# Full attention layer: the second projection half and the values of a slot change places on PE

## Chip, cores and metric

One core of a Trainium2 chip (trn2) runs the whole program in one launch. The metric is the device time of the execution in microseconds, as the median of several runs. Engines are named as in the profile: PE (TensorE) multiplies matrices into PSUM, PEld is its weight load, DVE is VectorE, ACT is ScalarE, POOL is GpSimd, and SP issues most of the DMAs.

## What is computed

Six layers run one after another on x, 8 batches of 512 tokens with 256 features: expert feed-forward, decay attention, expert feed-forward, causal attention, full attention, causal attention. Every layer takes the layernorm of x and adds its result to x. The change lies in the fifth, full attention with 16 heads of 16 features:

```python
def _L1_attn_ref(x, wq, bq, wk, bk, wv, bv, wo, bo):
    q = (x @ wq.T + bq).reshape(B, S, H, Hd).transpose(0, 2, 1, 3)
    k = (x @ wk.T + bk).reshape(B, S, H, Hd).transpose(0, 2, 1, 3)
    v = (x @ wv.T + bv).reshape(B, S, H, Hd).transpose(0, 2, 1, 3)
    scores = jnp.einsum('bhqd,bhkd->bhqk', q, k) / jnp.sqrt(jnp.asarray(Hd, x.dtype))
    weights = jax.nn.softmax(scores, axis=-1)
    out = jnp.einsum('bhqk,bhkd->bhqd', weights, v)
    return out.transpose(0, 2, 1, 3).reshape(B, S, D) @ wo.T + bo
...
x = x + _L1_attn_ref(_layernorm(x, axis=-1), ...)
```

## The kernel before

The three attention layers run as one pipeline, `attention`, over 24 items (three layers of 8 batches): items 0 to 7 are causal, 8 to 15 full, 16 to 23 causal. The loop runs over *hosts* i. The host is the item whose scores and values are computed in that part of the loop; beside it the same slots do preparatory work for items i + 1, i + 2 and i + 3, and finishing work for item i - 1. A host has four groups a of four heads, and each group is cut into steps s: four steps if the host is full, three if it is causal. One pair (a, s) is a *slot*; a full host has 16 of them, (0,0) to (3,3). A causal host's slots go through other branches of PE's loop.

In each slot of a full host PE does, in an order written out by hand (L1189 to L1204):

- `scores` (L1099): four heads side by side in tiles of 32 rows, 512 columns each, into PSUM banks 0 to 3. ACT takes the exponential of all four banks in one instruction (L1260). The next slot's scores wait for that (`exp_done`), since the banks are single.
- `project(i, half, 0)` and `project(i, half, 1)`: the two accumulating parts (KC = 2 chunks of the contraction) of one half of a projection into bank 7 with the full 128x128 array, fp32. These are called first half and second half of a slot in this document. `use_of` says what they belong to: slots (0,0) to (1,3) queries and keys of item i + 2 (L1153), (2,0) to (2,3) values of item i + 1 (L1157), (3,0) to (3,3) the output projection of item i - 1 (L1163). One use of bank 7 takes two slots, an even and an odd one. The last matmul of the odd slot signals `ring_full`, and a reader on ACT or DVE empties the bank and signals `ring_read`, for which the first half of the next use waits on PE.
- `rows(.., 0)` and `rows(.., 1)`: row tiles (L1115, and L1121 for the mask of a causal item), bf16 scores of item i + 2 in tiles of 64 rows into banks 4 and 5. DVE takes row maxima of them (L1280, L1274). Those banks are single too: each group of row tiles waits until DVE has reduced the one before (`row_read`).
- `values_before` (L1138): the values of the *previous* slot's quad of heads, four heads side by side in 32-column tiles, fp32, accumulated over a group's steps in bank 6. They wait for the exponential of that quad. ACT copies bank 6 out in the slot (a, 1) that follows a group's last values (L1235), and the exponential two quads on waits for them (`pv_done`).
- Before slots (0,0) and (3,0), `turn_x` (L1086): four transposes of the normalised x into bank 7, which wait for the reader of bank 7's use before.
- In slot (3,1) alone, the *turned* slot, a transpose of the row maxima (`turn_rows`, L1172) stands behind the first half, and DVE copies it (L1351). There the second half stands before the first row tiles. All other 15 slots have the first row tiles before it.

DVE's order in a slot of a full host is: reduce the first row tiles, then `other_work`, then reduce the second row tiles. `other_work` contains, among others, the readers of bank 7 that lie on DVE. In slots (2,1) and (2,3) it waits for `ring_full` of that very slot and adds the bias of the values while it writes them to SBUF (L1306, two instructions; L1303, copies, where the item is causal). In slots (3,1) and (3,3) it waits likewise and adds the output projection to x (L1316). The readers for queries and keys are on ACT (L1247, L1249) in the slot after the use is complete, (0,2), (1,0), (1,2), (2,0), in front of that slot's exponential; DVE only then rounds the copy to bf16 (L1291).

Where the item i + 2 is causal (hosts 14 and 15) it has 20 groups of row tiles instead of 32, with a mask behind them, and some of the places for row tiles stay empty: in host 15 the first ones of slots (0,0) to (1,1).

Of the kernel before, what the change touches and what calls it, by code (L numbers as in the profile page):

```python
# [38 lines left out]
def macaron_kernel(nc, x_in, dec_wqkv, dec_wout, dec_param, ffn_w, ffn_scale, ffn_masks, ffn_router,  # L39
# [3 lines left out]
    with ctx:  # L43
# [880 lines left out]
        def attention(name, kinds):  # L924
# [3 lines left out]
            def exists(j):  # L928
                return 0 <= j < NI
# [4 lines left out]
            def causal(j):  # L934
                return kinds[j // NBATCH] if exists(j) else True

            def steps(j):
                return 3 if causal(j) else 4

            def slots():  # L940
                return [(i, a, s) for i in HOSTS for a in range(NG) for s in range(steps(i))]
# [41 lines left out]
            def rows_at(i, a, s, place):  # L983
                per = ROW_PLACES[steps(i)]
                if place >= per[a][s]:
                    return range(0)
                at, cut = sum(map(sum, per[:a])) + sum(per[a][:s]) + place, LAST_AT[steps(i)] + 1
                first, end = rows_done(i - 1), rows_done(i)
                middle = entries_before(i + 2) if i >= -1 else 0
                if at < cut:  # L990
                    return range(first + (middle - first) * at // cut, first + (middle - first) * (at + 1) // cut)
                at, cut = at - cut, sum(map(sum, per)) - cut
                return range(middle + (end - middle) * at // cut, middle + (end - middle) * (at + 1) // cut)

            def turned_at(i, a, s):
                return i + 1 if (a, s) == TURN_AT[steps(i)] and exists(i + 1) else None
# [6 lines left out]
            def use_of(i, half):  # L1003
                kind, n, j = (("qk", half // 2, i + 2), ("qk", half // 2, i + 2), ("v", half // 2 - 4, i + 1),
                              ("out", half // 2 - 6, i - 1))[half // 4]
                return (kind, n, j) if exists(j) else None
# [22 lines left out]
            def group_before(i, a):  # L1029
                return (i, a - 1) if a else (i - 1, NG - 1)  # L1030
# [4 lines left out]
            with Semaphores(name) as sem, ExitStack() as bc:  # L1035
# [18 lines left out]
                def xnT_of(j):  # L1054
                    return xnT_odd if j % 2 else xnT
# [25 lines left out]
                def _(pe):  # L1081
# [21 lines left out]
                    def row_tiles(no):  # L1103
                        j, a, tiles = entry(no)
                        if no == entries_before(j):
                            pe.wait_ge(wide_landed[j % 2], landed(256, j))
                        if no > 0:
                            pe.wait_ge(row_read, no)
                        if no == entries_before(j) and j > 0:
                            pe.wait_ge(turn_read, j)  # L1110
                        for i2, tt, at in tiles:
                            w = P * (tt + 1) if causal(j) else T
                            for c in range(KC):
                                half = slice(64 * c, 64 * c + 64)
                                last = pe.matmul(pb[:, 4 + c, at:at + w], q64[half, j % 2, 2 * a + i2, tt * P:(tt + 1) * P],  # L1115
                                                 k64[half, j % 2, 2 * a + i2, 0:w], start=True, stop=not causal(j))
                            if causal(j):
                                for part in range(2):
                                    for c in range(KC):
                                        half = slice(64 * c, 64 * c + 64)  # L1120
                                        last = pe.matmul(pb[:, 4 + c, at + w - P:at + w], ident64[half, part, :],  # L1121
                                                         mask64[half, part, :], start=False, stop=part == 1)
                        last.then_inc(row_full, 1)
# [18 lines left out]
                    def project(i, half, part):  # L1142
                        if use_of(i, half) is None:
                            return
                        kind, n, j = use_of(i, half)
                        step = half % 2
                        w, w_out = (wcau, wcau_out) if causal(j) else (wfull, wfull_out)
                        if step == 0 and part == 0:
                            pe.wait_ge(ring_read, use_no[kind, n, j])
                        if kind == "qk":  # L1150
                            c, is_k = n // 2, n % 2
                            cols = slice(256 * step, 256 * step + 256)
                            last = pe.matmul(pb[:, 7, cols], w[:, part, is_k, c * P:(c + 1) * P],  # L1153
                                             xnT_of(j)[:, part, cols], start=part == 0, stop=part == 1)
                        elif kind == "v":
                            tt = 2 * n + step
                            last = pe.matmul(pb[:, 7, step * C:(step + 1) * C], xnT_of(j)[:, part, tt * P:(tt + 1) * P],  # L1157
                                             w[:, part, 2, :], start=part == 0, stop=part == 1)
                        else:
                            tt = 2 * n + step  # L1160
                            if n == 0 and step == 0:
                                pe.wait_ge(o_ready[part], j + 1)
                            last = pe.matmul(pb[:, 7, step * C:(step + 1) * C], o_t[:, part, tt * P:(tt + 1) * P],  # L1163
                                             w_out[:, part, :], start=part == 0, stop=part == 1)
                        if step == 1 and part == 1:
                            last.then_inc(ring_full, 1)
# [7 lines left out]
                    def rows(i, a, s, place):  # L1174
                        for no in rows_at(i, a, s, place):
                            row_tiles(no)

                    def values_before(i, a, s):
                        if s > 0:
                            if exists(i):  # L1180
                                values(i, a, s - 1)
                        else:
                            i, a = group_before(i, a)
                            if exists(i):
                                values(i, a, steps(i) - 1)
# [3 lines left out]
                    for i, a, s in slots():  # L1189
                        if turn_x_at(i, a, s):  # L1190
                            turn_x(*turn_x_at(i, a, s))
                        if exists(i):
                            scores(i, a, s)
                        if steps(i) == 4:
                            project(i, 4 * a + s, 0)
                            if turned_at(i, a, s) is not None:
                                turn_rows(i, a, s)
                                project(i, 4 * a + s, 1)
                                rows(i, a, s, 0)
                            else:  # L1200
                                rows(i, a, s, 0)
                                project(i, 4 * a + s, 1)
                            values_before(i, a, s)
                            rows(i, a, s, 1)  # L1204
                        elif s == 0:
                            rows(i, a, s, 0)
                            project(i, 4 * a, 0)
                            project(i, 4 * a, 1)
                            values_before(i, a, s)
                            turn_rows(i, a, s)  # L1210
                            rows(i, a, s, 1)
                        elif s == 1:
                            if a == NG - 1:
                                rows(i, a, s, 0)
                            project(i, 4 * a + 1, 0)
                            project(i, 4 * a + 1, 1)
                            rows(i, a, s, 1 if a == NG - 1 else 0)
                            values_before(i, a, s)
                        else:
                            rows(i, a, s, 0)  # L1220
                            for half in (4 * a + 2, 4 * a + 3):
                                project(i, half, 0)
                                project(i, half, 1)
                            rows(i, a, s, 1)
                            values_before(i, a, s)
# [338 lines left out]
```

## Time and profile before

| | us |
|---|---|
| median of 3 runs | 2053.93 |
| lowest and highest of them | 2051.66, 2054.9 |
| the profiled execution | 2058.92 |
| its span, first to last instruction | 2056.9 |
| busy in the span: PE | 1742.6 |
| DVE | 1245.6 |
| ACT | 832.7 |
| POOL | 756.6 |

The times in the rows below are from the profiled execution, counted from the start of its span. A line of the timeline is one instruction or several of one kind, with the start, the busy time, the engine, the line of the kernel, what is written and read, their number, and in brackets how long the engine was idle before and what ended the wait. "128*32 128x512" is the shape of the weights and of the moving operand. Weight loads (PEld) run ahead of the matmuls (PE) that use them, and the matmuls' ends are modelled. So the length of a group on PE is best read from its first weight load to the first weight load of the next group. PE's wait for a semaphore stands in the trace as idle time before a weight load, but the engine named there can be one that had been done for long.

### The profile page before, as it was taken

How to read it: one execution, taken by the hardware profiler on the slowest of the kernel's cores; microseconds unless marked ns; L12 is line 12 of the kernel's file. 1: busy time of each engine (PE TensorE's matmuls, PEld its weight loads, DVE VectorE, ACT ScalarE, POOL GpSimd, SP SyncE). 2: the span in 40 equal slices, each digit the busy share in tenths (PEclk: the TensorE clock that was granted, in tenths of full speed). 3: DMA queues.
4: the chain of work that ended last, by engine and by line, in shares of the span. 5: the costliest groups of instructions: out<-in, count | busy, mean ns of one | idle time of the engine just before them, and what ended most of it. 6: DMA issues, size and time to landing. Idle time of an engine off the chain costs nothing.

```text
span 2056.9 us, 34004 instructions
## 1 busy us (share of the span) xinstructions
PE 1742.6 (85%) x13352; PEld 872.2 (42%) x13352; DVE 1245.6 (61%) x2046; ACT 832.7 (40%) x842; POOL 756.6 (37%) x789
## 2 busy tenths in 40 slices
PE   5076799745836989999988999999999999999986
PEld 3065455424723444555533333333333355555442
DVE  5733688452336556666766777777776567776630
ACT  5022222241300344445533555555555544544442
POOL 4735163242322355444433221222311144444433
PEclk8589799867967889999999999999999999999985
DMA  9568020014865465556543344334533356666611
GB/s 380 187 176 198 0 29 13 0 53 146 232 81 73 60 93 85 78 87 89 89 73 54 64 73 74 59 60 70 76 70 59 63 85 95 100 98 98 96 44 42
DMA packets 154062, 185.21 MB, mean 90 GB/s; under 512 B 22769, under 2 KB 124593, under 8 KB 151857
## 3 DMA queue, kind: packets, MB, share of 16 engines
q1 hardware_dynamic: 141616, 166.13, 42.2%
q0 software_dynamic: 12288, 16.92, 4.3%
q8 instruction: 107, 1.75, 0.4%
q14 instruction: 51, 0.41, 0.1%
HBM read 67.05 MB, written 38.86 MB: 51 GB/s over the span
## 4 chain that ended last, share of the span: by engine, by line
PE 56%; DVE 5%; DMA 3%; POOL 3%; issue 2%; SPq 1%; DVEq 1%; ACT 1%; POOLq 0%
PE pb L1099 14%; PE pb L1138 12%; PE pb L1115 9%; PE pb L1153 8%; PE pb L1157 5%; PE pb L1163 4%; DVE wdec L1280 4%; PE pb L1121 2%; DMA work<-recips 2%; PE pb L1086 1%; DVEq L128 1%; SPq L1423 1%; POOL x_sb L671 1%; ACT work L1260 1%; POOL work L1405 1%
## 5 line engine op out<-in xcount | busy, mean ns | idle before, releaser
L1280 DVE TENSOR_REDUCE wdec<-pb 128x2 f32<-128x1024 f32 (+2 forms) x640 | 635.7, 1010 | 321.9 <-PE pb L1121 175.4
L1260 ACT ACTIVATE work<-pb 128x2048 f32<-128x2048 f32 x320 | 546.0, 1706 | 469.5 <-PE pb L1099 469.5
L1099 PE MATMUL pb<-arena 17*128 17x512 f32 (+3 forms) x3072 | 351.6, 543 | 4.4 <-ACT work L1260 3.9
L1138 PE MATMUL pb<-work 128*32 128x512 f32 (+3 forms) x3072 | 326.0, 513 | 11.1 <-POOL work L1405 10.8
L1115 PE MATMUL pb<-arena 64*128 64x512 bf16 (+3 forms) x1536 | 252.9, 338 | 66.1 <-DVE wdec L1280 51.3
L1405 POOL TENSOR_SCALAR_AFFINE_SELECT work<-work 128x512 f32<-128x512 f32 x256 | 163.1, 655 | 339.3 <-ACT work L1260 339.3
L1394 POOL TENSOR_TENSOR work<-work 128x512 bf16<-128x512 f32 x96 | 114.2, 1189 | 357.2 <-DVE work L1291 357.2
L1115 PEld LDWEIGHTS pb<-arena 64*128 64x128 bf16 x1536 | 75.1, 94 | 351.1 <-DVE wdec L1280 234.3
L1099 PEld LDWEIGHTS pb<-arena 17*128 17x128 f32 x3072 | 131.0, 190 | 132.5 <-issue 63.7
L671 POOL DMA_INDIRECT x_sb<-result_dram,slot_of x64 | 102.8, 1607 | 119.3 <-DMA result_dram<-work 102.1
L1121 PE MATMUL pb<-mask,ident 64*128 64x128 bf16 x2048 | 142.5, 222 | 0.0
L1274 DVE TENSOR_REDUCE wdec<-pb 128x4 f32<-128x1024 f32 x64 | 78.5, 1227 | 97.8 <-PE pb L1121 97.7
L594 PE MATMUL pb<-arena,work 128*128 x512 | 136.1, 391 | 0.0
L1373 POOL TENSOR_TENSOR work<-work 128x512 f32<-128x512 f32 x48 | 61.9, 1289 | 193.3 <-DMA work<-recips 193.2
L624 DVE SCALAR_TENSOR_TENSOR work<-pb,work,scale_b 128x256 f32<-128x256 f32 x128 | 61.9, 484 | 102.2 <-PE pb L594 102.2
L1138 PEld LDWEIGHTS pb<-work 128*32 128x32 f32 x3072 | 68.8, 111 | 123.1 <-issue 99.5
L562 ACT ACTIVATE work<-pb 128x256 f32<-128x256 f32 x128 | 49.1, 384 | 174.5 <-PE pb L573 173.7
L573 PE MATMUL pb<-ident,work 128*128 128x128 f32 x256 | 52.0, 288 | 71.9 <-DMA work<-sorted_dram 69.8
L1121 PEld LDWEIGHTS pb<-mask,ident 64*128 64x128 bf16 x2048 | 97.8, 97 | 27.4 <-issue 3.6
L271 POOL DMA_INDIRECT sorted_dram<-work,slot_of x64 | 73.2, 1144 | 62.5 <-DVEq L394 44.9
L594 PEld LDWEIGHTS pb<-arena,work 128*128 128x128 f32 x512 | 89.7, 195 | 8.9
L795 PE MATMUL pb<-xnT,wdec 128*128 128x512 f32 x192 | 92.0, 626 | 1.1 <-ACT xnT L760 1.1
(183 smaller groups left out, 2124.4 us busy)
## 6 DMA issues: line engine op xcount, KB each, us to landing
arena<-work SPq DMA_DIRECT2D x576, 128.0 KB, 4.7
work<-recips SPq DMA_DIRECT2D x96, 256.0 KB
work<-sorted_dram SPq DMA_DIRECT2D x64, 260.0 KB, 3.2
result_dram<-work SPq DMA_DIRECT2D x64, 256.0 KB, 2.6
sorted_dram<-work SPq DMA_DIRECT2D x1, 8320.0 KB, 27.5
arena<-in_ffn_masks SPq DMA_DIRECT2D x8, 1024.0 KB, 30.0
x_sb<-in_x_in SPq DMA_DIRECT2D x8, 512.0 KB, 8.4
out_x<-x_sb SPq DMA_DIRECT2D x8, 512.0 KB, 3.7
```

Source lines behind the costliest of these rows:

```text
L594: last = pe.matmul(pb[:, 4 + n % 4, 0:C], tilesT[:, n % 4, k, :], arena[:, bass.ds(w0 + k * C, C)], start=(k == 0), stop=(k == KC - 1))
L671: pool.indirect_dma_start(x_sb[:, t, :], None, result_dram[0:tiles * P, :], bass.IndirectOffsetOnAxis(ap=slot_of[:, t:t + 1], axis=0), bou ...
L1099: last = pe.matmul(pb[:, h, at:at + T - q0], k4[rows, i % 2, a, c * P:(c + 1) * P], q4[rows, i % 2, a, q0:T], start=True, stop=True)
L1115: last = pe.matmul(pb[:, 4 + c, at:at + w], q64[half, j % 2, 2 * a + i2, tt * P:(tt + 1) * P], k64[half, j % 2, 2 * a + i2, 0:w], start=Tr ...
L1121: last = pe.matmul(pb[:, 4 + c, at + w - P:at + w], ident64[half, part, :], mask64[half, part, :], start=False, stop=part == 1)
L1138: last = pe.matmul(pb[32 * h:32 * h + 32, 6, q0:T], v_aug[:, i % 2, c, a % 2, e, :], probs[:, n % 2, h, at:at + T - q0], start=s == 0, sto ...
L1153: last = pe.matmul(pb[:, 7, cols], w[:, part, is_k, c * P:(c + 1) * P], xnT_of(j)[:, part, cols], start=part == 0, stop=part == 1)
L1157: last = pe.matmul(pb[:, 7, step * C:(step + 1) * C], xnT_of(j)[:, part, tt * P:(tt + 1) * P], w[:, part, 2, :], start=part == 0, stop=par ...
L1260: act.activation(probs[:, n % 2, :, 0:w], pb[:, 0:G, 0:w], ACT.Exp, scale=HD ** -0.5).then_inc(exp_done, 1)
L1280: last = dve.tensor_reduce(row_cols[:, :, i2, 4 * g + tt], pb[:, 4:6, at:at + w], AX_X, ALU.max)
L1394: pool.tensor_tensor(mid[:, n, :], qk_at(j, n), hi[:, n, :], ALU.subtract).then_inc(mid_done, 1)
L1405: pool.affine_select(out=tri, in_=tri, compare_op=ALU.is_ge, fill=0.0, base=0, pattern=[[0, G], [1, P]], channel_multiplier=-1).then_inc(s ...
```

## The change

In slots of a full host that are not turned, the values of the previous quad are issued right behind the first row tiles, and the second half of the projection comes after them, before the second row tiles. In the turned slot the order stays: second half, first row tiles, values, second row tiles. Causal hosts are untouched. No instruction is added or dropped, and the orders on ACT, DVE, POOL and SP stay as they are.

```diff
@@ -1199,8 +1199,10 @@
                                 rows(i, a, s, 0)
                             else:
                                 rows(i, a, s, 0)
+                                values_before(i, a, s)
                                 project(i, 4 * a + s, 1)
-                            values_before(i, a, s)
+                            if turned_at(i, a, s) is not None:
+                                values_before(i, a, s)
                             rows(i, a, s, 1)
                         elif s == 0:
                             rows(i, a, s, 0)
```

## Rows read from the trace of the kernel before

**Rows 1.** The page, busy time by engine, share of the span and number of instructions.

```profile
PE 1742.6 (85%) x13352; PEld 872.2 (42%) x13352; DVE 1245.6 (61%) x2046; ACT 832.7 (40%) x842; POOL 756.6 (37%) x789
```

**Rows 2.** Busy times: stretch, length, PE, PEld, DVE, ACT, POOL, PEclk, DMA; hosts 9 to 14.

```profile
1186.20:1578.70 392.50, 390.13 (x2405) 127.90 (x2404) 284.80 (x351) 215.20 (x156) 92.47 (x86) 1.00 0.42 67
```

**Rows 3.** Timeline, one ordinary slot of a full host, weight loads of its groups.

```profile
1405.78 0.31 PEld L1099 LDWEIGHTS pb<-arena 17*128 17x128 f32 x8 [0.23 <-issue]
...
1406.85 0.30 PEld L1153 LDWEIGHTS pb<-xnT,wfull 128*128 128x128 f32 x2 [0.76 <-issue]
...
1407.48 0.10 PEld L1115 LDWEIGHTS pb<-arena 64*128 64x128 bf16 x2 [0.33 <-DVE wdec L1280]
...
1407.80 0.30 PEld L1153 LDWEIGHTS pb<-xnT,wfull 128*128 128x128 f32 x2 [0.23 <-issue]
...
1408.43 0.16 PEld L1138 LDWEIGHTS pb<-work 128*32 128x32 f32 x8 [0.33 <-issue]
...
1409.42 0.10 PEld L1115 LDWEIGHTS pb<-arena 64*128 64x128 bf16 x2 [0.84 <-DVE wdec L1280]
...
1409.75 0.31 PEld L1099 LDWEIGHTS pb<-arena 17*128 17x128 f32 x8 [0.23 <-issue]
```

**Rows 4.** Timeline, the turned slot (3,1) of host 13.

```profile
1501.11 0.27 PE L1172 MATMUL pb<-ident,wdec 128*64 128x128 f32 x1
...
1501.42 0.28 DVE L1351 COPY wdec<-pb 64x128 f32<-64x128 f32 x1 [0.58 <-PE pb L1172]
1501.82 0.12 PEld L1115 LDWEIGHTS pb<-arena 64*128 64x128 bf16 x2 [0.40 <-issue]
...
1502.17 0.16 PEld L1138 LDWEIGHTS pb<-work 128*32 128x32 f32 x8 [0.23 <-issue]
...
1502.28 1.23 DVE L1280 TENSOR_REDUCE wdec<-pb 128x2 f32<-128x1024 f32 x1 [0.58 <-PE pb L1115]
...
1503.56 0.10 PEld L1115 LDWEIGHTS pb<-arena 64*128 64x128 bf16 x2 [1.23 <-DVE wdec L1280]
```

**Rows 5.** Timeline of PE's weight loads, a slot of host 15 without first row tiles.

```profile
1594.32 0.73 PEld L1153 LDWEIGHTS pb<-work,wcau 128*128 128x128 f32 x4 [0.76 <-issue]
1595.38 0.16 PEld L1138 LDWEIGHTS pb<-work 128*32 128x32 f32 x8 [0.33 <-issue]
```

**Rows 6.** Groups by line, hosts 8 to 15: count, busy, mean ns, idle before.

```profile
L1260 ACT ACTIVATE work<-pb 128x2048 f32<-128x2048 f32 x128 | 240.3, 1877 | 189.7 <-PE pb L1099 189.7
...
L1249 ACT ACTIVATE work<-pb,bias_qk 128x512 f32<-128x512 f32 x24 | 16.4, 682 | 0.0
```

**Rows 7.** Timeline, slot (2,3) of host 13 and the transposes behind it.

```profile
1492.89 0.70 PE L1157 MATMUL pb<-wfull,xnT 128*128 128x256 f32 x2
...
1494.14 0.75 DVE L1306 TENSOR_TENSOR work<-pb,bias_v 128x256 f32<-128x256 f32 x2
...
1494.94 0.42 PEld L1086 LDWEIGHTS pb<-ident,xn 128*128 128x128 f32 x4 [0.33 <-DVE work L1306]
```

**Rows 8.** Timeline, slots (3,3) of host 13 and of host 14.

```profile
1509.87 0.30 PEld L1163 LDWEIGHTS pb<-wfull_out,wdec 128*128 128x128 f32 x2 [0.23 <-issue]
...
1511.13 0.68 DVE L1316 SCALAR_TENSOR_TENSOR x_sb<-pb,x_sb 128x512 f32<-128x512 f32 x1
...
1511.86 0.20 PEld L1086 LDWEIGHTS pb<-ident,xn 128*128 128x128 f32 x2 [0.27 <-DVE x_sb L1316]
...
1576.02 0.30 PEld L1163 LDWEIGHTS pb<-wfull_out,wdec 128*128 128x128 f32 x2
...
1578.08 0.42 PEld L1086 LDWEIGHTS pb<-ident,xn 128*128 128x128 f32 x4
```

**Rows 9.** Timeline, slot (2,1) of host 13 and the first row tiles after it.

```profile
1486.20 0.74 DVE L1306 TENSOR_TENSOR work<-pb,bias_v 128x256 f32<-128x256 f32 x2
...
1487.01 1.23 DVE L1280 TENSOR_REDUCE wdec<-pb 128x2 f32<-128x1024 f32 x1
...
1488.60 0.10 PEld L1115 LDWEIGHTS pb<-arena 64*128 64x128 bf16 x2 [0.33 <-DVE wdec L1280]
```

## Prediction

> **What bounds the kernel now.** I read the page first: PE is busy for 85% of the span, more than any other engine [rows 1]. The change touches only slots of the full-attention layer (hosts 8 to 15, 128 slots), so I asked next for the busy times of that stretch, about a quarter of the span. In hosts 9 to 14, the middle of it, PE is busy for 390.13 of 392.50 us at a granted clock of 1.00, which is the 2.4 GHz level [rows 2]. DVE has 284.80 us there, ACT 215.20. So here PE sets the time, and the question is only whether PE's own work grows and whether PE begins to wait.
>
> The order of time shows an ordinary slot as six groups on PE. From one group's first weight load to the next one's: scores 1.07, first projection half 0.63, row tiles 0.32, second half 0.63, values 0.99, row tiles 0.33, together 3.97 us [rows 3]. What the reader is to see: the times of a group do not depend on which group follows it. Beside them DVE reduces each pair of row tiles, and the next row tiles wait for that reduce. From the first row tiles to the second is 1.94 us on PE. In the turned slot, where PE does wait for the reduce, the same way takes 1.74 us (1501.82 to 1503.56), of which 1.28 lie between the start of the reduce and the next load [rows 4]. So the loop over DVE has 0.2 us to spare, and half a microsecond of lateness on DVE is more than it can swallow.
>
> **The change, part by part.** It adds no instruction and removes none. In 120 of the 128 slots (all but the turned one of each host) the order rows, half, values, rows becomes rows, values, half, rows. Two things move: values start 0.63 us earlier, the second half starts 0.99 us later.
>
> *The groups themselves.* The six groups stay six, so I count 3.97 us for an ordinary slot as before. Values straight behind row tiles is in the trace only in the turned slot: 0.35 us from the row tiles to values (1501.82 to 1502.17) where the ordinary distance is 0.32 [rows 3, 4]. But there the row tiles were issued straight behind a wait, so PE's queue had nothing stored up; in the changed slots the wait is over 0.2 us before. I take 0 and keep 0.03 x 120 = 3.6 us as the upper end. A half straight behind values is not in the trace at all. It costs 0.63 behind scores and 0.63 behind row tiles [rows 3], so I take 0.63. Bounds: 0.43 below (what a second half costs that follows the first without anything between, below), and above as much again, 0.83.
>
> *Host 15 has no row tiles between the halves in its first six slots.* There the two halves run as one group of four loads that takes 1.06 us (1594.32 to 1595.38) [rows 5]; apart they are 2 x 0.63 = 1.26. The change puts values between them: 6 x 0.20 = 1.2 us. Hence also the 0.43: a half in the same form as its forerunner costs 1.06 - 0.63, and each fresh group pays 0.20 more.
>
> What the Trainium skill states on this goes two ways. "TensorEngine Tiling (Array Packing)", section Tiling Modes, has it that a change of tiling mode drains the engine; that agrees with the 0.20 us, and by it the split costs its 1.2 us and the other slots, with as many changes of mode as before, nothing. "TensorE: Matmul & The Clock Gate", Part 2, has it that PE pulls a weight load ahead of running matmuls when it targets the background buffer; were that enough here, the split would be free and the sum below 8.8 us instead of 10.0. Here the loads of each fresh group are exposed, so the trace speaks for the first.
>
> *Values earlier.* Who waits for values: ACT's exponential of the quad after next (all 189.7 us that ACT idles before it end with PE's scores, none with values [rows 6]) and the copy of the group's sum on ACT a slot later. Neither is on the path. Worth 0.
>
> *The second half later.* In odd slots it completes a bank-7 use and releases a reader. ACT's copies of queries and keys come in the next slot, when the exponential ends. The half is done 0.74 us after its load, now at 1.07 + 0.63 + 0.32 + 1.00 + 0.74 = 3.76 us from the slot's start; the next exponential has to wait for the next slot's scores, not before 3.97 + 1.07 = 5.04, and the copy takes 0.68 [rows 6]. It fits: 0. POOL's normalising step that waits for the last half of the output projection has three slots or more before its reader: 0. SP's queue waits only on POOL's, ACT's and DVE's results of these: 0.
>
> DVE is different: in slots (2,1), (2,3) and (3,3) it reads bank 7 between the two reduces of the same slot, and waits there. Queued behind that wait on DVE are the bank-7 reader itself, the reduce of the second row tiles, and behind the reader on PE the transposes of x.
>
> Slot (2,3) [rows 7]: the half is loaded at 1492.89. Now values go to 1492.89, the half to 1492.89 + 1.00 = 1493.89. Its matmuls end 0.70 after the load (row of that half), and DVE follows 0.04 after a matmul's end (the turning transpose ends at 1501.11 + 0.27 = 1501.38, DVE's copy begins at 1501.42 [rows 4]). So the bias additions start at 1494.63 instead of 1494.14: 0.49 later. The transposes of x were already waiting for them (1494.94, 0.80 after the additions began), so they start at 1495.43: **0.49 us** of PE's time. The second reduce ends then at 1494.63 + 0.81 + 1.23 (0.81 from [rows 9]) = 1496.67, and before the next row tiles PE has scores and a half to do (1.70 behind the transposes, so 1497.13 at the earliest): nothing more. Eight hosts: 3.9 us.
>
> Slot (3,3) [rows 8]: the half goes from 1509.87 to 1510.86, the addition into x from 1511.13 to 1510.86 + 0.74 = 1511.60, 0.47 later; the transposes, loaded 0.73 after its start, wait for it as before: 0.47 in six hosts. In hosts 14 and 15 masked row tiles stretch the slot: the half at 1576.02 goes to 1577.01, the addition to 1577.75 and the transposes to 1578.48 instead of 1578.08: 0.40 each. Together 2.8 + 0.8 = 3.6 us.
>
> Slot (2,1) [rows 9]: the same additions with the same 0.49, but no transposes behind them; the reduce counts. The additions go from 1486.20 to 1486.69, the second reduce, 0.81 behind, from 1487.01 to 1487.50; 1.28 behind its start, as in [rows 4], PE can load the next slot's row tiles: at 1488.78, and they were loaded at 1488.60: 0.18 us. Seven hosts (host 15 has no second row tiles there): 1.3 us.
>
> Sum: 3.9 + 3.6 + 1.3 + 1.2 = **10.0 us slower**. As PE has no idle time in this stage, nothing gives it back; the causal layers before and behind run the same code. The profiled execution took 2058.92 us (span 2056.9), 5.0 over the median of the three runs, 2053.93; on its own scale the changed kernel takes 2068.9. I forecast the median of runs: 2053.93 + 10.0 = 2063.9.
>
> **The rivals.**
> 1. *Values behind row tiles always cost the 0.03 us of the turned slot.* 3.6 us on top, 2067.5. For it: the one place in the trace with that pair. Against: there PE's queue was empty. Chance 0.15.
> 2. *The lateness on DVE is swallowed* (the reader is released earlier than I put it, by 0.4 us and more): only the split of host 15 and a little remains, 2055 to 2058. Against: PE's transposes are already released by exactly these DVE instructions, as their rows say [rows 7, 8], so there is no cover. Chance 0.10.
> 3. *Faster: a half behind values runs without the 0.20 us of a fresh group*, at 0.43 as a half behind a half. Values and halves both use all 128 rows, and only the columns differ, so it could be. It would save 120 x 0.20 = 24 us and lose the split's cost: 2053.93 - 24 + 8.8 = 2038.7. It decides from 0.08 us a slot on (10.0 / 120). Against: the half pays the same 0.63 behind two different forerunners, scores (tiles of 32 rows) and row tiles (tiles of 64 rows) [rows 3]. Chance 0.07.
> 4. *A half behind values costs more than any group seen*, by 0.1 us a slot: 12 us on top, 2076. Nothing in the trace for it but that the pair is unseen. Chance 0.06.
>
> **How the numbers follow.** The forecast has 0.62, with 2061 to 2066 as its own range. The range of 8 in 10 takes in rival 1 and the nearer end of rival 2: 2058 to 2069. A difference of about 0.2%, 4.1 us, is what a measurement can tell from none: below 2049.8 is faster, above 2058.0 slower. Faster is rival 3, 0.07; within is rival 2, 0.10; slower is the rest, 0.83.
>
> **What would show it.** In the changed kernel's order of time: ordinary slots still 3.97 us, with the half 0.63 and values 0.99 (rivals 1, 3, 4 show here as 4.00, 3.77, 4.07). In slot (2,3) the bias additions begin 2.06 us behind the first row tiles' load instead of 1.57, the transposes 2.86 instead of 2.37. In the slot after (2,1) the first row tiles wait for DVE. In host 15's first six slots 0.20 us more each. The prediction is wrong if the full layer's stretch grows by clearly other than 10 us, or if another stage moves.

## The result, and the profile after

The changed kernel takes 2066.13 us (median of 4 runs, 2064.38 to 2071.73); the kernel before, in the same comparison, 2052.8 us (4 runs, 2050.88 to 2054.9). The ratio is 1.0069, with a 95% interval from 1.0046 to 1.0093: slower by 9 to 19 us, 13.3 by the medians. The forecast was 2063.9, 10.0 slower. Ratios here leave out the two executions, in all the runs below, that took over 1.5% longer than the fastest of their kernel, at a lower granted clock.

The profiled execution took 2071.73 us with a span of 2069.7, 12.8 over the span of before. Its page has the same number of instructions on every engine, and DVE and POOL as busy as they were [rows 1]:

```profile
PE 1754.2 (85%) x13352; PEld 874.7 (42%) x13352; DVE 1244.8 (60%) x2046; ACT 836.0 (40%) x842; POOL 756.8 (37%) x789
```

PE's 11.6 us more are not work added: a second execution of the same code has PE busy for 1732.0 us, less than before. PE's busy time follows its clock, whose mean is 0.904 in the first and 0.920 in the second. ACT's 3.3 us more lie in the full layer, where each of its lines is as busy as before within 0.1 us, so its instructions overlap less there.

Where the time went is read by stage. These are the busy times by stretch (columns as in [rows 2]; the last line of each fence sums up the three) for host 8, hosts 9 to 14 and host 15, first of the kernel before, where only the middle one was shown (there with its borders 0.04 us off):

```profile
1117.78:1186.22 68.44, 65.27 (x398) 21.30 (x397) 49.09 (x61) 35.93 (x26) 18.93 (x18) 1.00 0.39 63
...
1578.66:1642.73 64.07, 63.35 (x522) 24.95 (x521) 33.31 (x55) 35.58 (x26) 10.65 (x9) 1.00 0.42 68
sum 524.95, PE 518.69 PEld 174.11 DVE 367.14 ACT 286.71 POOL 122.05; mean PE 172.90 PEld 58.04 DVE 122.38 ACT 95.57 POOL 40.68
```

and of the changed one:

```profile
1115.69:1187.77 72.08, 68.31 (x398) 22.01 (x397) 49.41 (x61) 36.25 (x26) 17.41 (x17) 0.95 0.37 60
1187.77:1586.20 398.43, 390.45 (x2401) 127.71 (x2400) 284.80 (x351) 217.81 (x156) 92.38 (x87) 1.00 0.41 66
1586.20:1652.37 66.17, 64.61 (x522) 24.43 (x522) 33.51 (x55) 35.79 (x26) 10.71 (x10) 1.00 0.40 66
sum 536.68, PE 523.37 PEld 174.14 DVE 367.71 ACT 289.86 POOL 120.51; mean PE 174.46 PEld 58.05 DVE 122.57 ACT 96.62 POOL 40.17
```

Hosts 9 to 14 take 398.43 instead of 392.44 us, 6.0 more, and PE's busy time in them is the same within 0.4 (390.45 against 390.07): PE waits. Host 15 takes 2.1 more, of which PE is busy for 1.3. Host 8 takes 3.6 more, but here the granted clock is 0.95 and not 1.00: for part of it PE ran at the 1.2 GHz level.

An ordinary slot has kept its length. The timeline of PE's weight loads, to set beside [rows 3]:

```profile
1457.83 0.30 PEld L1153 LDWEIGHTS pb<-work,wfull 128*128 128x128 f32 x2 [0.76 <-issue]
1458.46 0.10 PEld L1115 LDWEIGHTS pb<-arena 64*128 64x128 bf16 x2 [0.33 <-DVE wdec L1282]
1458.78 0.16 PEld L1138 LDWEIGHTS pb<-work 128*32 128x32 f32 x8 [0.23 <-issue]
1459.78 0.30 PEld L1153 LDWEIGHTS pb<-work,wfull 128*128 128x128 f32 x2 [0.84 <-issue]
1460.40 0.10 PEld L1115 LDWEIGHTS pb<-arena 64*128 64x128 bf16 x2 [0.33 <-DVE wdec L1282]
...
1461.80 0.30 PEld L1153 LDWEIGHTS pb<-work,wfull 128*128 128x128 f32 x2 [0.76 <-ACT work L1251]
```

From first half to first half it is 3.97 us (1457.83 to 1461.80). Values directly behind row tiles leave these their 0.32 (1458.46 to 1458.78), and the half behind values takes 0.62 to 0.63 (1459.78 to 1460.40). Values themselves take 1.00 (1458.78 to 1459.78). The two pairs of groups that the trace of before didn't show cost nothing of their own.

The loss is in slots (2,3) and (3,3). The timeline of (2,3) in host 13, beside [rows 7] (the lines of the kernel are two further down):

```profile
1498.51 0.16 PEld L1138 LDWEIGHTS pb<-work 128*32 128x32 f32 x8 [0.23 <-issue]
...
1499.50 0.70 PE L1157 MATMUL pb<-wfull,xnT 128*128 128x256 f32 x2
1500.13 0.10 PEld L1115 LDWEIGHTS pb<-arena 64*128 64x128 bf16 x2 [0.33 <-DVE wdec L1282]
...
1500.24 0.76 DVE L1308 TENSOR_TENSOR work<-pb,bias_v 128x256 f32<-128x256 f32 x2 [0.40 <-PE pb L1157]
1500.91 1.22 DVE L1282 TENSOR_REDUCE wdec<-pb 128x2 f32<-128x1024 f32 x1
1501.05 0.42 PEld L1086 LDWEIGHTS pb<-ident,xn 128*128 128x128 f32 x4 [0.82 <-DVE work L1308]
```

DVE is now idle for 0.40 us in front of the bias additions, until the second half has ended, and the weight loads of the transposes are idle for 0.82 us until the additions have ended, where it was 0.33 [rows 7]. (3,3) shows the same, beside [rows 8]:

```profile
1517.71 0.69 DVE L1318 SCALAR_TENSOR_TENSOR x_sb<-pb,x_sb 128x512 f32<-128x512 f32 x1 [0.40 <-PE pb L1163]
...
1518.46 0.42 PEld L1086 LDWEIGHTS pb<-ident,xn 128*128 128x128 f32 x4 [0.76 <-DVE x_sb L1318]
```

and the waits of the layer's stretch, summed up, name the same two places (who waited for whom, us, times, longest):

```profile
PEld pb L1086 <- DVE work L1308: 5.8, 7, 0.8
PEld pb L1086 <- DVE x_sb L1318: 5.6, 8, 0.8
```

Before, these were 2.3 us in 7 and 1.6 us in 6 waits.

Behind slot (2,1) almost nothing is lost. DVE's additions and reduce in it, and the first half and the first row tiles of (2,2), to set beside [rows 9]:

```profile
1492.27 0.76 DVE L1308 TENSOR_TENSOR work<-pb,bias_v 128x256 f32<-128x256 f32 x2 [0.40 <-PE pb L1157]
...
1492.95 1.22 DVE L1282 TENSOR_REDUCE wdec<-pb 128x2 f32<-128x1024 f32 x1
...
1493.56 0.30 PEld L1157 LDWEIGHTS pb<-wfull,xnT 128*128 128x128 f32 x2 [0.76 <-DVE work L1308]
...
1494.22 0.10 PEld L1115 LDWEIGHTS pb<-arena 64*128 64x128 bf16 x2 [0.36 <-DVE wdec L1282]
```

The half and the row tiles are 0.66 us apart instead of 0.63 (1487.97 to 1488.60 before): PE waits 0.03 us for the reduce. The reduce begins 0.68 us behind the additions here, where it was 0.81 [rows 9]. In the kernel before it was waiting for its row tiles. This is the same slot there:

```profile
1484.63 0.10 PEld L1115 LDWEIGHTS pb<-arena 64*128 64x128 bf16 x2 [0.33 <-DVE wdec L1280]
...
1485.06 1.23 DVE L1280 TENSOR_REDUCE wdec<-pb 128x2 f32<-128x1024 f32 x1 [0.80 <-PE pb L1115]
...
1486.58 0.10 PEld L1115 LDWEIGHTS pb<-arena 64*128 64x128 bf16 x2 [0.84 <-DVE wdec L1280]
```

The first reduce waits for its row tiles and begins 0.43 us behind their load. The second, at 1487.01 [rows 9], begins 0.43 behind its own too.

### The profile page after: what moved, and what is told of

It reads as the page before. It is cut to its first block, busy times and chain, and to the rows that moved or that the text cites. A ratio compares the mean times of both kernels' runs of the same rounds, so it can differ in the third digit from the quotient of the medians.

```text
span 2069.7 us, 34004 instructions
## 1 busy us (share of the span) xinstructions
PE 1754.2 (85%) x13352; PEld 874.7 (42%) x13352; DVE 1244.8 (60%) x2046; ACT 836.0 (40%) x842; POOL 756.8 (37%) x789
## 4 chain that ended last, share of the span: by engine, by line
PE 56%; DVE 6%; DMA 3%; POOL 2%; issue 2%; DVEq 1%; SPq 1%; ACT 1%; POOLq 0%
PE pb L1099 14%; PE pb L1138 12%; PE pb L1115 8%; PE pb L1153 8%; PE pb L1157 5%; PE pb L1163 5%; DVE wdec L1282 4%; PE pb L1121 2%; DMA work<-recips 2%; PE pb L1086 1%; DVEq L128 1%; POOL x_sb L671 1%; SPq L1425 1%; ACT work L1262 1%; POOL work L1407 1%
```

## The experiments

All but the first change the kernel before. Theory A is the prediction's: PE loses time because the reader of bank 7 on DVE, inside the slot, is released later, and host 15 loses the pairing of its halves. The theory's figures for the experiments already use what the changed kernel's trace showed, 0.49, 0.42 and 0.03 us a slot.

**The changed kernel again.** 

> The changed kernel once more, unaltered. Its trace holds 9.1 us more than before in the full layer's slots: 8 x 0.49 in (2,3), 6 x 0.49 and 2 x 0.42 in (3,3), 7 x 0.03 behind (2,1), 6 x 0.20 in host 15; the rest of its 13.3 us lay in stretches at the 1.2 GHz level elsewhere. Theory A (the waits are all there is): 9 us, ratio 1.0044. Rival B (the change also costs in the rest of the program, by way of the clock or otherwise): 13 us again, ratio 1.0065.

Measured: 2070.75 us (12 runs) against 2060.22 us (35 runs) of before on the same chip, ratio 1.0049, interval 1.0024 to 1.0074. Its span was 2051.8 us, 17.9 under that of the first profile of the same code, and of its stretches the first and the sum:

```profile
1108.44:1177.89 69.45, 65.33 (x398) 21.27 (x397) 49.31 (x61) 36.26 (x26) 19.58 (x18) 1.00 0.40 64
...
sum 534.02, PE 520.37 PEld 173.43 DVE 367.62 ACT 289.88 POOL 122.79; mean PE 173.46 PEld 57.81 DVE 122.54 ACT 96.63 POOL 40.93
```

The layer takes 534.02 - 524.95 = 9.1 us more than before. Hosts 9 to 14 (398.40) and 15 (66.17) agree with the first profile to 0.03 us; only host 8 differs, 69.45 against 72.08, and its clock is 1.00 here. So 2.6 us of the first profile's loss were the clock in that one execution, and they lay inside the layer, not elsewhere as the expectation has it; only 1.1 of its 12.8 us lay outside.

Theory A's 9.1 (ratio 1.0044) lies in this interval, and rival B's 1.0065 does too. The stage doesn't part them either, as B speaks of the rest of the program. The granted clock, which every run gives beside its time, does. Averaged over the 12 runs of the changed kernel and the 34 of before that the ratio uses, the clock is the same, 0.910 and 0.910, and the times are 2068.4 and 2060.0 us, 8.4 apart. A straight line through clock and time of these runs, which is an estimate, gives about 14 us for each 0.01 of clock and leaves 8.3 us between the kernels at equal clock, with a 95% interval from 6.6 to 10.1. The 9.1 us of the layer lie in it, B's 13 don't. So on average over these runs the change doesn't lower the clock, and it costs what the layer shows. The same working gives 0.6, 7.7 and 1.5 us, each to within 1.9, for the next three experiments, where the layer shows 1.2, 7.9 and 1.2.

**The readers' slots keep the old order.**

```diff
                                 rows(i, a, s, 0)
+                                if (a, s) not in ((2, 1), (2, 3), (3, 3)):
+                                    values_before(i, a, s)
                                 project(i, 4 * a + s, 1)
-                            values_before(i, a, s)
+                            if turned_at(i, a, s) is not None or not ((a, s) not in ((2, 1), (2, 3), (3, 3))):
+                                values_before(i, a, s)
```

> The new order in all slots but (2,1), (2,3) and (3,3), which keep the order of before. Theory A (DVE's wait for bank 7 inside the slot is the cost): the transposes behind (2,3) and (3,3) start as before, so only host 15's split of the two halves is left, 1.2 us, ratio 1.0006. Rival C (the new order itself costs in each slot, or the clock reacts to it): most of the loss stays, 9 to 13 us.

Measured: ratio 1.0 (0.997 to 1.0029), with 96 slots in the new order. The stretches:

```profile
1112.64:1181.09 68.45, 65.27 (x399) 21.27 (x398) 49.08 (x61) 36.26 (x26) 18.10 (x17) 1.00 0.39 63
1181.09:1573.55 392.46, 390.08 (x2401) 127.77 (x2401) 284.69 (x351) 217.81 (x156) 92.47 (x86) 1.00 0.42 67
1573.55:1638.81 65.26, 64.54 (x523) 24.42 (x522) 33.30 (x55) 35.79 (x26) 10.66 (x9) 1.00 0.41 67
```

Hosts 8 to 14 are back at the length of before (68.45 and 392.46 against 68.44 and 392.44), and host 15 keeps 1.2 us more (65.26 against 64.07), its split. Outside host 15, the new order as such costs nothing and gives nothing. Rival C, by which most of the loss would have stayed, falls here.

**Only the readers' slots get the new order.** The same edit with the condition turned round.

```diff
+                                if (a, s) in ((2, 1), (2, 3), (3, 3)):
+                                    values_before(i, a, s)
                                 project(i, 4 * a + s, 1)
-                            values_before(i, a, s)
+                            if turned_at(i, a, s) is not None or not ((a, s) in ((2, 1), (2, 3), (3, 3))):
+                                values_before(i, a, s)
```

> The new order only in slots (2,1), (2,3) and (3,3), 24 of 128. Theory A: 8 x 0.49 + 6 x 0.49 + 2 x 0.42 + 7 x 0.03 = 7.9 us slower than before, ratio 1.0038. Rival C: 24 of 120 changed slots give a fifth of the loss, 2 to 3 us.

Measured: ratio 1.0016 (0.9986 to 1.0046), which holds 1.0038 and also no change; the stage is clearer:

```profile
1173.62:1572.05 398.43, 390.45 (x2402) 127.74 (x2401) 284.76 (x351) 215.20 (x156) 92.37 (x87) 1.00 0.41 66
...
sum 532.86, PE 519.20 PEld 173.92 DVE 367.56 ACT 286.71 POOL 122.62; mean PE 173.07 PEld 57.97 DVE 122.52 ACT 95.57 POOL 40.87
```

532.86 - 524.95 = 7.9 us, the whole of theory A's figure, from 24 slots. Hosts 9 to 14 are as long as in the full change, 398.43.

**Only host 15's slots without first row tiles get it.**

```diff
+                                if len(rows_at(i, a, s, 0)) == 0:
+                                    values_before(i, a, s)
                                 project(i, 4 * a + s, 1)
-                            values_before(i, a, s)
+                            if turned_at(i, a, s) is not None or not (len(rows_at(i, a, s, 0)) == 0):
+                                values_before(i, a, s)
```

> The new order only where there are no first row tiles, which is in six slots of host 15. Each of them should read 3.87 instead of 3.68 (or 3.76 instead of 3.56) us in the order of time, 1.2 us in all, ratio 1.0006, which the clock can't tell from none. If a weight load of the second half could be pulled ahead under the values, the slots would keep their 3.68.

Measured: ratio 1.0018 (0.9993 to 1.0043), no difference that whole-kernel times can tell. In the stage only host 15 is longer, by 1.2 us (65.25 against 64.07). Its weight loads, beside [rows 5]:

```profile
1583.84 0.30 PEld L1153 LDWEIGHTS pb<-work,wcau 128*128 128x128 f32 x2 [0.76 <-ACT work L1250]
1584.47 0.16 PEld L1138 LDWEIGHTS pb<-work 128*32 128x32 f32 x8 [0.33 <-issue]
1585.47 0.30 PEld L1153 LDWEIGHTS pb<-work,wcau 128*128 128x128 f32 x2 [0.84 <-issue]
1586.10 0.10 PEld L1115 LDWEIGHTS pb<-arena 64*128 64x128 bf16 x2 [0.33 <-issue]
```

Each half takes 0.63 us, 1.26 together, where the pair took 1.06. From first half to first half it is 3.87 us (1583.84 to 1587.71), as expected. The three parts add up: 7.9 from the readers' slots and 1.2 from the split are the 9.1 of the full change.

**DVE late, PE's order untouched.** So far PE's order and the lateness came together. The next two edits part them. They add work whose result nobody reads.

```diff
                     def other_work(i, a, s):
                         last_step = s == steps(i) - 1
+                        if steps(i) == 4 and (a, s) in ((2, 1), (2, 3), (3, 3)):
+                            for _ in range(1):
+                                dve.bn_stats(wq[:, 8 * _:8 * _ + 6], wq[:, 256:512])
```

> PE's order as before. On DVE one extra instruction (statistics of 256 columns, 0.41 us busy, 0.33 to 0.40 from one to the next) stands in front of the reader of bank 7 in slots (2,1), (2,3) and (3,3). It is work added, nothing reads it. Theory A (PE's loss is the lateness of that reader, whatever makes it late): the transposes behind (2,3) and (3,3) start as much later, 14 x 0.36 and 2 x 0.28 (masked slots have 0.08 to spare), and (2,1) costs nothing, as it has 0.46 to spare: about 5.6 us (5.1 to 6.2) in the full layer's slots. Rival C (the order of PE's groups is the cost): 0.

Measured, in the profile of its single run: hosts 9 to 14 and host 15 take 4.4 us more than before; host 8 had a clock of 0.98 and is left out.

```profile
1182.28:1578.57 396.29, 390.28 (x2401) 127.81 (x2400) 288.82 (x369) 215.20 (x156) 92.46 (x86) 1.00 0.41 66
1578.57:1643.23 64.66, 63.43 (x522) 24.93 (x522) 34.21 (x58) 35.58 (x26) 10.66 (x9) 1.00 0.42 68
```

The timeline of slot (2,3):

```profile
1492.82 0.42 DVE L1288 BATCH_NORM_STATS2 wq<-wq 128x6 f32<-128x256 f32 x1
1493.15 0.74 DVE L1309 TENSOR_TENSOR work<-pb,bias_v 128x256 f32<-128x256 f32 x2
...
1493.94 0.42 PEld L1086 LDWEIGHTS pb<-ident,xn 128*128 128x128 f32 x4 [0.66 <-DVE work L1309]
```

The added instruction puts the additions back by 0.33 us (1492.82 to 1493.15) and the transposes' wait grows by the same, from 0.33 to 0.66. Seven hosts x 0.33 in (2,3), five x 0.33 and two x 0.26 in (3,3) are 4.5 us: nothing is left for slot (2,1), as theory A said. With 0.66 for host 8 it would be 5.1 us, the lower end of what was expected. PE's order is that of before and PE loses time, which speaks against rival C once more.

**Twice as late.** `range(2)` in place of `range(1)`.

> As with one extra instruction, but two of them (0.66 to 0.80 us). Theory A: 14 x 0.73 and 2 x 0.65 at the transposes, and now (2,1) goes over its 0.46 of slack and costs 0.2 to 0.34 in seven hosts: 13.4 us (11.8 to 15), ratio 1.006. If (2,1) had no slack, as the prediction had it with 0.81 for DVE's own pace there, it would cost 0.4 to 0.5 instead. Rival C: 0.

Measured: ratio 1.0068 (1.0033 to 1.0102); the layer 536.60 us, 11.6 more than before:

```profile
sum 536.60, PE 519.48 PEld 173.95 DVE 380.94 ACT 286.74 POOL 121.65; mean PE 173.16 PEld 57.98 DVE 126.98 ACT 95.58 POOL 40.55
```

That is just under what was expected (11.8 to 15), since the two instructions make 0.66 us and not 0.73. The whole kernel took more than the layer shows: at equal clock, worked out as above, 16.2 us with an interval from 13.4 to 19.1. These are five runs, and where the other 4.6 us lie isn't shown. Slot (2,1) and what follows it, where the second reduce binds:

```profile
1490.09 0.74 DVE L1288 BATCH_NORM_STATS2 wq<-wq 128x6 f32<-128x256 f32 x2
...
1490.75 0.74 DVE L1309 TENSOR_TENSOR work<-pb,bias_v 128x256 f32<-128x256 f32 x2
...
1491.41 1.22 DVE L1280 TENSOR_REDUCE wdec<-pb 128x2 f32<-128x1024 f32 x1
1491.86 0.30 PEld L1157 LDWEIGHTS pb<-wfull,xnT 128*128 128x128 f32 x2 [0.76 <-DVE work L1309]
1492.68 0.10 PEld L1115 LDWEIGHTS pb<-arena 64*128 64x128 bf16 x2 [0.52 <-DVE wdec L1280]
```

The row tiles come 0.82 behind the first half instead of 0.63: 0.19 us. The reader is 0.66 us late there, so 0.47 of it was swallowed, against 0.46 expected. With the lateness as dose, (2,3) loses 0 with the old order, 0.33, 0.49 (the change) and 0.66: one for one. (2,1) loses 0, 0, 0.03 and 0.19: only what lies above 0.46.

**Both halves together, everywhere.** If a fresh group costs 0.20 us, why not pair the halves in every slot?

```diff
                             else:
+                                project(i, 4 * a + s, 1)
                                 rows(i, a, s, 0)
-                                project(i, 4 * a + s, 1)
```

> Both halves of the projection stand together in front of the first row tiles in all slots but the turned ones. The pair takes 1.06 instead of 1.26 us. But from the first row tiles to the second only the values are left, 0.32 + 1.00 = 1.32 us, and the loop over DVE's reduce takes 1.74: PE waits 0.42. Theory A: an ordinary slot takes 3.97 - 0.20 + 0.42 = 4.19 us, and the layer some 24 to 28 us more, ratio 1.013. If the loop over DVE were not the limit that I take it for, the slot would take 3.77 and the kernel win 20 us and more.

Measured: 2081.32 us against 2054.97, ratio 1.0133 (1.0098 to 1.0168). The layer takes 24.7 us more (549.69), and an ordinary slot 4.17 (second row tiles at 1484.10 and 1488.27):

```profile
1485.49 0.73 PEld L1157 LDWEIGHTS pb<-wfull,xnT 128*128 128x128 f32 x4 [0.76 <-issue]
1486.55 0.10 PEld L1115 LDWEIGHTS pb<-arena 64*128 64x128 bf16 x2 [0.33 <-issue]
...
1486.99 1.23 DVE L1280 TENSOR_REDUCE wdec<-pb 128x2 f32<-128x1024 f32 x1 [1.17 <-PE pb L1115]
...
1488.27 0.10 PEld L1115 LDWEIGHTS pb<-arena 64*128 64x128 bf16 x2 [1.24 <-DVE wdec L1280]
```

The pair takes 1.06 us, as cheap as forecast, and then PE stands before the second row tiles: 1486.55 to 1488.27 is 1.72 us where row tiles and values need 1.32, so 0.40 are waited and 0.20 saved. The wait ends 0.05 behind the reduce (1486.99 + 1.23 = 1488.22).

**Paired only where DVE's loop is far.**

```diff
+                            elif len(rows_at(i, a, s, 1)) == 0 and (a, s) != (2, 3):
+                                project(i, 4 * a + s, 1)
+                                rows(i, a, s, 0)
                             else:
                                 rows(i, a, s, 0)
                                 project(i, 4 * a + s, 1)
```

> The order of before, with the halves paired only in slots that have first row tiles and no second ones, without (2,3): five slots of host 15, (1,2) to (2,2). There the next row tiles are a whole slot away, so DVE's loop can't bind, and each slot should take 0.20 us less: 1.0 us less in the layer's slots (523.96 instead of 524.96 us), too little for the clock. The only version here that should lie below the kernel of before.

Measured: 2054.96 against 2054.97 us, ratio 1.002 (0.9989 to 1.005): no difference that whole-kernel times can tell. In the stage host 15 takes 63.08 instead of 64.07 us, all else is as before:

```profile
1567.62:1630.70 63.08, 62.36 (x522) 25.34 (x521) 33.30 (x55) 35.57 (x26) 10.66 (x9) 1.00 0.42 69
sum 523.99, PE 517.72 PEld 174.45 DVE 367.10 ACT 286.71 POOL 122.73; mean PE 172.57 PEld 58.15 DVE 122.37 ACT 95.57 POOL 40.91
```

It is the only version with a shorter layer than before, by 1.0 us.

## Why the prediction held, and where it missed

The path was right: PE waits where its transposes wait for DVE's reader of bank 7, and host 15 pays for the split. One term of the sum was mis-sized. The measured 2066.13 us lie in the wide range (2058 to 2069) and just outside the forecast's own narrow one (2061 to 2066). How near the total came is no test of the sum: the same code has its median at 2070.75 in the second comparison. The layer's stretch is the test.

- *An ordinary slot stays at 3.97 us*: so it was. Rivals 1, 3 and 4, with 0.03, -0.20 and 0.10 us for an ordinary slot, are out; the 96 slots of the second experiment cost nothing, but for the split in six of them. The 0.35 in front of values in the turned slot [rows 4] is still there (1507.92 to 1508.27 in the changed kernel). The prediction put it down to row tiles issued straight behind a wait. That reason isn't borne out: with the halves paired everywhere, row tiles behind a wait of 1.24 us were followed by the next group's load after 0.32 (1488.27 to 1488.59). What makes the 0.03 us isn't shown.
- *The split in host 15, 1.2 us*: 1.2 measured, alone and inside the change. That a half in another tile form than the group before it pays more agrees with what the Trainium skill says in "TensorEngine Tiling (Array Packing)", Tiling Modes, of the drain at a change of mode; the number is the trace's, 0.20 us for a half. No run here parts a drain from a weight load that can't go ahead; that the load is pulled ahead and the split free is out.
- *(2,3), 0.49 us in eight hosts*: 0.49 measured; the additions begin 2.06 us behind the load of the first row tiles (1498.18) and the transposes 2.87, where 2.06 and 2.86 were forecast.
- *(3,3), 0.47 and 0.40*: 0.49 and 0.42 measured. The half moved by 1.00 instead of 0.99 us, and from the start of the addition to the load of the transposes it is 0.75 (1517.71 to 1518.46) where 0.73 was used.
- *(2,1), 0.18 us in seven hosts, 1.3 us*: **this term was mis-sized**; 0.03 measured, 0.2 us. I took the 0.81 us between the start of the additions and the second reduce [rows 9] for DVE's own pace. It was not: the reduce began at 1487.01 because only then the second row tiles were there, and DVE had been waiting without a mark in the row (they were loaded at 1486.58, 0.43 before, which is the distance of a reduce whose wait is marked). At its own pace DVE is through after 0.67 to 0.68 (1500.24 to 1500.91, 1492.27 to 1492.95 above). So the slot had 0.46 us of slack and not 0.31. The two experiments with a late DVE show this slack from both sides.
- *Nothing gives the loss back*: the layer's stretch grew by 9.1 us where the sum said 10.0; the 0.9 missing is that term (1.1), less the 0.2 by which (3,3) cost more.
- *ACT, POOL and SP cost nothing*: in the second experiment they have the late halves of the 96 slots, and hosts 8 to 14 don't grow.
- *Rival 2, the lateness swallowed*: only in (2,1), and there nearly whole.

The measured 13.3 us are more than the 9.1 of the stage. 9.1 us are a ratio of 1.0044, in the second comparison's interval and just below the first one's (from 1.0046). The second comparison has more runs and gives 8.3 us at equal clock; the first one's further 4 us don't come back in it. The changed kernel's two profiled executions differ by 15 us outside the layer, 1533.0 against 1517.8 (span less the layer), with a mean granted clock over the whole span of 0.904 in the longer and 0.920 in the shorter one. So it is for all ten profiles, whatever the kernel: outside the layer the four with a mean clock of 0.910 or less take 1532 to 1535 us, the six with 0.913 or more 1517 to 1526.

In the first profile 2.6 us lay in the layer itself, in host 8, at a clock of 0.95. Such a dip was in one profile of two of the changed kernel and, smaller, in the one with a single late DVE instruction, and not in the other eight. That the change makes it more frequent can't be excluded from these profiles, though the clocks averaged over the runs show no cost of it. What it takes to bring it about stays open.

## What to carry to other kernels

When a step is moved on the engine that sets the time, its own length is the smaller question. Ask who reads its result, whether that reader stands in an in-order queue within the same stretch, and what on the bounding engine waits for the reader: here 0.99 us of moving cost nothing in the 90 slots where nobody waited, and half a microsecond in each of the 16 in front of transposes that already waited. And before an interval between two instructions is used as an engine's pace, look whether the second one could have begun earlier; 0.81 us here was somebody else's arrival.

## What the runs showed of the hardware

- A full-array fp32 half cost the same behind each group of another tile form: 0.63 us behind scores, row tiles or values, and 0.43 behind a half. So reordering these groups was free on PE, and pairing two halves saved 0.20, where DVE's loop left room.
- DVE's next instruction begins before others see the end of the one before: the reduce began at 1500.91, 0.09 before the additions' busy time ended (1500.24 + 0.76), while the transposes that needed the same additions were loaded at 1501.05, 0.14 later. A statistics instruction with 0.42 us of busy time put the next one back by only 0.33.
